# Scan and gated attention on one core: a skip term's addition by a transfer, and three pieces of work put elsewhere

## What was changed

The addition of the input to `y_next` is no longer a GpSimd instruction but a transfer that GpSimd issues and that accumulates into `y_next`; the multiplication before it moves one step ahead (step 6), the transfer is issued in step 7, and its readers and the load of the input after next wait for the transfer's semaphore. The sum of state 14 stands before the second mix instead of behind it. ScalarE's copy of the similarity matrix to 16 bits, and VectorE's rest of it, stand behind the first preparation. The last block's weights are spread into `v`, as soon as the last scan and the mixes of the block before are done.

```diff
-POOL_PREP = ["skip", "yinit", "u"]
+POOL_PREP = ["skip", "u"]
...
+        last_rw = v[:].rearrange("p n h l -> p (n h l)").rearrange("p (k j c) -> p k j c", k=2, j=KO)
...
-        v_twice = sem("v_twice")
+        v_twice, y_begun = sem("v_twice"), sem("y_begun")
... SyncE
-                        e.wait_ge(pool_prep, step(POOL_PREP, "yinit", i + 1))
+                        e.wait_ge(y_begun, (i + 2) * 16)
                         load_x(i + 2)
...
                     for k in range(2):
-                        wait_filled(e, i, "pv" if k else "pt23")
+                        if i == LAST - 1:
+                            wait(e, scan_done, NB * 2 * NS)
+                            wait(e, mixed, (i - 2) * T)
+                        else:
+                            wait_filled(e, i, "pv" if k else "pt23")
                         for odd in range(2):
                             rows = rw_rows[(i - 2) % 2].rearrange("(j h) t -> h j t", h=2)[odd][:, k * 2 * P:(k + 1) * 2 * P]
-                            e.dma_start(spread_rw[odd * HD:(odd + 1) * HD, k],
+                            e.dma_start((last_rw if i == LAST - 1 else spread_rw)[odd * HD:(odd + 1) * HD, k],
                                         rows.partition_broadcast(HD)).then_inc(rw_spread[k], 16)
... GpSimd, add_c
                 if n == 0:
 
+                    pool.wait_ge(y_begun, (i + 1) * 16)
                     wait(pool, read_out, i * READS)
... GpSimd, mix_heads
-                                spread_rw[:, t // 2, :, t % 2 * P:(t % 2 + 1) * P], ALU.mult).then_inc(mixed, 1)
+                                (last_rw if b == NB - 1 else spread_rw)[:, t // 2, :, t % 2 * P:(t % 2 + 1) * P], ALU.mult).then_inc(mixed, 1)
... GpSimd, one
                     if "scan" in before and n == 0:
                         add_c(i - 1, NS - 2)
+                    if "output" in on and n == 0:
+                        mix_heads(i - 1, i - 3, 1)
...
-                        if n == 7:
+                        if n == 6:
                             wait(pool, act_prep, step(ACT_PREP, "xn", i + 1))
...
                             g.tensor_tensor(y_next[:], xn[:], over_tiles(dskip[:]), ALU.mult).then_inc(pool_prep, 1)
-                        if n == 8:
+                        if n == 7:
                             wait(pool, pool_prep, step(POOL_PREP, "skip", i + 1))
-                            g.tensor_tensor(y_next[:], y_next[:], xt[:], ALU.add).then_inc(pool_prep, 1)
+                            g.dma_start(y_next[:], xt[:], accum_op=ALU.add).then_inc(y_begun, 16)
...
-                    if "attend" in on and n in (14, 15):
-                        if n == 14:
-                            wait_read(pool, i, "pv")
-                        mix_heads(i, i - 2, n - 14)
+                    if "attend" in on and n == 14:
+                        wait_read(pool, i, "pv")
+                        mix_heads(i, i - 2, 0)
... ScalarE
+            def split_similarity():
 
                 act.wait_ge(vec_setup, step(VEC_SETUP, "sim", 0))
                 a.activation(simhi[:], simf[:], ACT.Copy).then_inc(act_setup, 1)
...
                     if i == -1 and n == 6:
                         set_up_constants()
+                    if i == -1 and n == 12:
+                        split_similarity()
... VectorE
                 w.reciprocal(sgate[:], sgate[:]).then_inc(vec_setup, 1)
+                dve.wait_ge(pool_const, 9)
+
+            def split_similarity():
 
                 dve.wait_ge(act_setup, step(ACT_SETUP, "simhi", 0))
                 w.tensor_tensor(simlo[:], simf[:], simhi[:], ALU.subtract).then_inc(vec_setup, 1)
-                set_up("simlo")
-                dve.wait_ge(pool_const, 9)
...
                 if n == 0 and k == 0:
-                    dve.wait_ge(pool_prep, step(POOL_PREP, "yinit", i))
+                    dve.wait_ge(y_begun, (i + 1) * 16)
...
                     if i == -1 and n == 14:
                         scale_of_weights()
+                        split_similarity()
```

## The computation

```python
x = x + _L0_attn_ref(_layernorm(x), ...)
    # xp = x @ W_x.T -> dt_lowrank, B, C;  dt = softplus(dt_lowrank @ W_dt.T + b_dt)
    # h = exp(dt*A) * h + dt*B*x ;  y = sum_n h_n*C_n ;  returns y + x * D_param
x = x + _L0_ffn_ref(_layernorm(x), ...)
    # rw = _gating(x, sim_matrix, gates)                 # softmax over the experts kept
    # q, k, v = sum_e rw_e * (x @ proj_e)                # 64 wide
    # attn = softmax(causal(q k^T / 8)) v
    # mixed = attn[:, :, None, :] * rw[..., None];  return einsum('bted,edc->btc', mixed, o_proj)
```

## Baseline

| what | value |
|---|---|
| median of 3 runs (lowest, highest) | 1453.54 us (1453.47, 1454.12) |
| profiled execution: its own time, its span | 1451.63 us, 1449.4 us |
| busy share of the span | PE 87%, DVE 88%, ACT 62%, POOL 89% |
| busy us in the 550 us from 700 to 1250 | PE 511.43, DVE 516.48, ACT 372.14, POOL 531.48 |
| busy us in the 86 us from 33 to 119 | PE 41.23, DVE 66.66, ACT 51.87, POOL 85.86 |
| POOL idle before L461 in 700 to 1250, for ACT's ytmp | 18.4 us, in 6.6 blocks |
| POOL L494 (skip) and L497 (its addition), 16 each | 2364 ns and 2359 ns each |
| POOL L450 (v), L461 (yside), L473 (mixT), one of each | 2364, 1847 and 2367 ns |

### One profiled run, no edit

The page is one execution under the profiler, slowest core; times in us unless marked ns, Lnnn a source line. Parts: engine busy times, 40 slices in busy tenths (PEclk is TensorE's granted clock), DMA queues, the critical chain, the costliest instruction groups (busy, mean ns, idle before and its releaser), DMA issues.

```text
span 1449.4 us, 29493 instructions
## 1 busy us (share of the span) xinstructions
PE 1263.6 (87%) x10743; PEld 1095.4 (76%) x10743; DVE 1280.8 (88%) x2808; ACT 892.0 (62%) x1902; POOL 1290.4 (89%) x621
## 2 busy tenths in 40 slices
PE   2554969899998989999898989989899999989998
PEld 1434857888787877878787887878788787868896
DVE  6967999999999999999999999999999999899641
ACT  3756658575766758475775758576675847565211
POOL 3999979999999999999999999999999999998122
PEclk8555989999999999999999999999999999999999
DMA  6040303214060413306050321406041330502033
GB/s 234 8 160 1 134 1 118 75 60 147 16 192 14 147 47 118 89 17 190 16 183 9 134 73 62 145 17 192 15 148 45 119 89 17 176 16 61 16 60 87
DMA packets 63619, 124.91 MB, mean 86 GB/s; under 512 B 4146, under 2 KB 54515, under 8 KB 55027
## 3 DMA queue, kind: packets, MB, share of 16 engines
q1 hardware_dynamic: 63474, 123.03, 27.3%
HBM read 113.58 MB, written 9.44 MB: 85 GB/s over the span
## 4 chain that ended last, share of the span: by engine, by line
POOL 43%; issue 26%; DVE 14%; PE 13%; ACT 3%; DMA 2%; POOLq 0%; SPq 0%; DVEq 0%; ACTq 0%
POOL yside L461 21%; POOL v L450 16%; DVE h L838 6%; PE mb L1092 6%; POOL mixT L473 5%; PE mb L1111 3%; PE hT L1079 2%; ACT ytmp L552 2%; DVE qkv L890 1%; DMA late<-rw_rows 1%; DVE acc L890 1%; PE mb L1120 1%; PE mb L1101 1%; DVE y L857 1%; DVE mb L906 1%
## 5 line engine op out<-in xcount | busy, mean ns | idle before, releaser
L838 DVE TENSOR_TENSOR_SCAN h<-abar,v 128x512 f32<-128x512 f32 x512 | 619.8, 1212 | 3.7 <-POOL v L450 2.5
L450 POOL TENSOR_TENSOR v<-u,bb 128x1024 f32<-128x1024 f32 x256 | 604.2, 2364 | 0.1
L540 ACT ACTIVATE abar<-dt,negA 128x512 f32<-128x512 f32 x512 | 355.3, 694 | 332.2 <-DVE h L838 327.8
L1092 PE MATMUL mb<-whi,xhi 128*128 128x192 f16 x2048 | 506.3, 247 | 1.1 <-DVE acc L890 0.8
L1092 PE MATMUL mb<-wlo,xhi 128*128 128x192 f16 x2048 | 506.0, 247 | 0.0
L1092 PE MATMUL mb<-whi,xlo 128*128 128x192 f16 x2048 | 505.9, 247 | 0.0
L461 POOL TENSOR_TENSOR yside<-yside,ytmp 128x768 f32<-128x768 f32 x224 | 413.6, 1847 | 43.3 <-ACT ytmp L552 42.6
L1079 PE MATMUL hT<-ident,h 128*128 128x128 f32 x2048 | 288.4, 287 | 127.1 <-ACT ytmp L552 71.6
L1079 PEld LDWEIGHTS hT<-ident,h 128*128 128x128 f32 x2048 | 241.6, 148 | 162.6 <-DVE h L838 128.5
L890 DVE SCALAR_TENSOR_TENSOR acc<-mb,rws,acc 128x192 f32<-128x192 f32 x896 | 312.8, 407 | 39.8 <-PE mb L1092 37.9
L552 ACT ACTIVATE ytmp<-hT,cs 128x256 f32<-128x256 f32 x720 | 286.7, 465 | 50.3 <-DVE y L857 24.5
(11 more groups left out here) (132 smaller groups left out, 1152.5 us busy)
## 6 DMA issues: line engine op xcount, KB each, us to landing
bb<-b_rows SPq DMA_DIRECT2D x64, 1024.0 KB, 9.2
late<-rw_rows SPq DMA_DIRECT2D x64, 512.0 KB, 7.5
xt<-x_dram SPq DMA_DIRECT2D x16, 512.0 KB, 5.9
out_dram<-outt SPq DMA_DIRECT2D x15, 512.0 KB, 2.9
late<-Wqkv_dram SPq DMA_DIRECT2D x1, 3072.0 KB, 11.7
wo<-Wo_dram SPq DMA_DIRECT2D x1, 1024.0 KB, 7.5
b_rows<-dtl SPq DMA_DIRECT2D x16, 32.0 KB, 1.6
rw_rows<-rwT SPq DMA_DIRECT2D x16, 32.0 KB, 4.5
```

What stands on the lines that cost most here:

```text
L450: g.tensor_tensor(v[:, n % 4], u[:, i % 2], bb[:, n, :].unsqueeze(1).broadcast_to([P, CH, L]), ALU.mult).then_inc(v_done, 1)
L540: a.activation(abar[half][:], dt[:, i % 2, half, :], ACT.Exp, scale=negA[:, half, n:n + 1]).then_inc(abar_done, 1)
L838: w.tensor_tensor_scan(h[:, n % 2, half, :], abar[half][:], v[:, n % 4, half, :], 0.0, ALU.mult, ALU.add).then_inc(scan_done, 1)
L1092: ins = m.matmul(dst, s[:, xs, c, t * P:(t + 1) * P], wt[:, c, e * QKV:(e + 1) * QKV], start=j == 0, stop=j == len(parts) - 1)
```

## On the chip

The edit saved 0.51% of the run time.

| what | before | after |
|---|---|---|
| median (lowest, highest), 5 runs each | 1453.54 us (1452.12, 1456.26) | 1446.21 us (1445.91, 1447.21) |
| ratio, with its 95% interval | | 0.9949 (0.9934 to 0.9964) |
| profiled execution: time, span | 1451.63, 1449.4 us | 1445.91, 1444.1 us |
| busy share POOL, DVE | 89%, 88% | 88%, 89% |

A forecast was written before the change was run, and what follows sets the result against it. It took waits at start, first block and drain as the bound, not GpSimd's 97% busy share in steady state. Terms 3.0 + 1.0 + 0.5 + 1.7, about 6 us, taken as 5.5, gave 1448.0 us, range 1441 to 1455.

The forecast's parts named there:

- The start: Before the first block: dt begins at about 23.9 instead of 27.28 us once the similarity's copy moves; gain 2.5 to 3.3 us.
- The first block: Block 0, where others wait for GpSimd: the dropped addition of 2.36 us, less the transfer's issue, gains an estimated 1 us.
- the feared case: Each of 14 blocks: the issue holds GpSimd 6.5 us, making them 1.3 us longer, about 1467 us; slower given 0.14.
- Steady state: The 14 blocks: relief of GpSimd, 97% busy but hardly waited for, lands in its own waiting; 0 to 1.5 us together.
- The last state's sum ahead of the mix: In the 14 blocks: likewise lands in GpSimd's own waiting, within the 0 to 1.5 us counted for steady state.
- The drain: After the scans: last mix ends near 1430.0, TensorE follows at once at 1430.97 instead of 1432.6; gain 1.7 us.

## Afterwards

### Why the prediction was right, and where it was not

The prediction was 1448.0 us (1441 to 1455), faster; measured were 1446.21 us, ratio 0.9949 (0.9934 to 0.9964). The main cause is the start: moving the similarity's copy and its remainder behind the first preparation, and nothing else, made the kernel 5.4 us faster (0.9963, 0.9951 to 0.9975). Its trace has 3.7 us of that at the first scan; another 1.5 us come in the blocks 1 to 13, and why is not shown. Two smaller gains stand beside it. The sum ahead of the mix alone made the kernel 2.0 us faster (0.9986, 0.9975 to 0.9996). The early spread of the last weights was not run alone, but in the three traces that have it TensorE's last 80 matmuls are one unbroken run, and in the four without it TensorE stands idle 1.0 to 1.8 us in front of the last 64. The transfer, for which a GpSimd instruction of 2.36 us in each block was given up, adds nothing: the change without it is as fast (0.9949, 0.9937 to 0.9961), and the transfer alone is slower by a trifle (1.0009, 1.0001 to 1.0018). Added up, 5.4 + 2.0 - 1.3 and 1.0 to 1.8 come to 7.1 to 7.9 us, against 7.3 between the medians; each interval is 2.5 to 3.5 us wide, so the medians do not settle the small terms.

- **The start, predicted 2.5 to 3.3 us: right, slightly too small.** The reading was that VectorE's step size dt waits for ScalarE, and that the reduction of the weights is the next bound. After the change dt starts at 23.58 us instead of 27.28, directly behind the reduction: 3.7 us. Of these 0.30 come from the reduction itself, which had been taken to stay in its place and begins at 16.86 instead of 17.16 us. What had been set aside for a transfer that slows the weights' load was not needed: the load landed in 11.9 us instead of 11.7. In three traces the first scan came 0.95 to 1.8 us later than in the kernel that has the same work there, and in each of them TensorE's four matmuls for dt took 3.78 instead of 1.98 us; a start of 2.6 us belongs to the spread of this kernel.
- **The first block, predicted a gain of 1 us: wrong, and the step that failed.** The step was that the saved addition, less the issue, counts there once, since others wait for GpSimd in that block. The issue was even cheap (0.86 us), so the feared case, an issue of 6.5 us, did not come either. But with it the block became 3.1 us longer, because VectorE's fourth split of the weights took 12.92 us instead of 2.17. With block 0's transfer replaced by an addition in the same place the split took 2.18 us and the block lost nothing; with the transfer alone it took 12.95. That the transfer in the addition's place brings the hold is shown by these; how, is argued only. The transfer's own data is hardly the reason: every such transfer landed within 6.0 us of its issue, here at 67.94, and the hold lasted to 84.97. Either the issue changes how GpSimd's instructions follow each other, or the shorter list lets the split arrive at another of them: the two held splits came during `yside`, the 26 others during `v` or the multiplication, and no run separates the two. For the issue speaks the following. In the kernel before, the split gets in between two instructions of GpSimd and makes the second wait (3.31 instead of 1.82 us). Behind the issue the instructions of GpSimd overlap in the records by about 0.3 us (68.55 + 2.65 against 70.87) instead of 0.04, two `v` end without letting VectorE in, and it gets in only when GpSimd stands still (4.68 us, waiting for ScalarE). The Trainium skill says, in "SBUF — State Buffer", section "Who interferes with whom", that a VectorE instruction with two SBUF inputs contends with a GpSimd instruction that reads SBUF, and that whoever issues first has the shared ports for the whole instruction. The traces without a transfer agree (the split ends 1.6 us behind GpSimd's instruction); the hold over six GpSimd instructions goes further than it says.
- **Steady state, GpSimd's relief predicted to land in its own waiting: right.** GpSimd waited 10.7 us more in 700 us, and with the transfer alone the blocks 1 to 15 came out 0.24 us longer. A 97% busy engine for which nobody waits was not the bound: the waits named that; the busy share and the chain of the profile's page, which ran through GpSimd for 43% of the span, did not.
- **The last state's sum ahead of the mix, predicted to win next to nothing: mis-sized.** The only wait of VectorE for GpSimd in 700 us (1.3 us, at the end of block 14) was read and then set aside. It is what the new order removed: alone, that order wins 1.44 us between block 0 and the end of the scans, most of it in block 14 (1.36). The whole change wins more there (2.5 us), 1.2 of it in the blocks 1 to 13; the kernels with the earlier start win 0.9 to 1.5 us in these blocks, the transfer alone loses 0.2, and what makes this gain stays open.
- **The drain, predicted 1.7 us: right.** The last mix began 0.08 us behind its other input instead of 2.61, the 1.77 us for which TensorE had stood idle before the last projection are gone, and the trace of the whole change won 2.3 us from the end of the scans on. That number spreads too: with the addition kept in block 0 alone it was 0.8 us, at a lower granted clock in the last attention (0.51 instead of 0.62).

The total was hit in part by luck. Forecast were 3.0 + 1.0 + 0.5 + 1.7 us for start, first block, steady state and drain, of which 5.5 were taken; the trace shows 3.69 - 3.14 + 2.53 + 2.26, which is 5.34. A loss of 3.1 us in block 0, expected as a gain, was made good by a larger start, a larger drain and the blocks behind it. How much of the 3.1 us the median pays stays open: without the hold, in block 0 alone, the kernel measured 1445.45 us (0.9951, 0.9939 to 0.9964), and its one trace had lost the lead by the last output, the last 1.5 us of it in the drain at a lower granted clock; its start, with slower matmuls, had been 0.95 us later besides.

### What to carry to other kernels

Count an engine's relief by the waits of others for it, not by its own busy share: 97% busy and waited for once is worth that one wait. At the start and in the drain, where little overlaps, an instruction that stands in an in-order list before the critical one can hold the critical one up to the next bound: here the copy's wait of 5.33 us was worth 3.7, as far as the reduction, and moving it cost nothing that the traces show. Before an instruction becomes a transfer issued by GpSimd, look for VectorE instructions with two SBUF inputs behind it; they may have lived on the gap that the old instruction left.

### What the runs showed of the hardware that was not expected

- A transfer that accumulates 512 KB within SBUF holds GpSimd's queue for 0.82 to 1.01 us and lands in 4.5 us (4.5 to 6.0), yet GpSimd's instructions behind it let a two-input VectorE instruction in only after 11.3 us (72.05 to 83.34), until GpSimd had to wait for something else.
- A VectorE instruction on 128x16 elements takes 2.10 us beside a GpSimd addition and 0.17 to 0.18 without one. This gave the transfer alone 1.9 us at the start, which is not added to the gain of moving the copy: both together start 3.69 us earlier, the copy alone 3.68.
- TensorE's matmuls for the first dt took 1.98 us in four of the seven traces and 3.78 in three; the granted clock recorded from 18 to 24 us was 0.93 to 1.00 in all seven, so here the matmul's own duration tells more than the recorded clock.
